# First layer norm of a transformer block: statistics and normalization of the next tile ahead of the evictions of this one

### What does this kernel compute?

```python
def _mhsa(X, ln_g, ln_b, Wq, bq, Wk, bk, Wv, bv, Wo, bo):
    mu = jnp.mean(X, axis=-1, keepdims=True)
    var = jnp.mean(jnp.square(X - mu), axis=-1, keepdims=True)
    Xn = (X - mu) * jax.lax.rsqrt(var + EPS) * ln_g + ln_b
    Q = split_heads(Xn @ Wq + bq)          # 16 heads of 128
    K = split_heads(Xn @ Wk + bk)
    V = split_heads(Xn @ Wv + bv)
    scores = jnp.einsum('bhqd,bhkd->bhqk', Q, K) / jnp.sqrt(jnp.float32(D_HEAD))
    scores = jnp.where(causal, scores, jnp.float32(-jnp.inf))
    A = jax.nn.softmax(scores, axis=-1)
    AV = jnp.einsum('bhqk,bhkd->bhqd', A, V)
    return AV @ Wo + bo                    # heads joined first

x = _layernorm(x + _mhsa(x, ...))
# gate, up and down weights are 4-bit codes with scales, MLP width 16384
x = _layernorm(x + down(gelu(gate(x)) * up(x)))
```

### What does the change do?

ScalarE's loop normalizes tiles 0 and 1 in its first step and tile i+1 in step i, ahead of its evictions of the turned parts of tile i. VectorE's loop takes the statistics in the same way: of tiles 0 and 1 first, then of tile i+1 ahead of its evictions of tile i. TensorE's program, the loads, the buffers and the semaphores stay as they are.

```diff
--- before.py
+++ after.py
@@ -470,10 +470,12 @@
 
             for i in range(17):
                 if i < 16:
-                    act.wait_ge(S["ln"], i + 1)
-                    if i >= 2:
-                        act.wait_ge(S["xt"], 4 * (i - 1))
-                    normalize(XN[i % 2], XIN[i % 3], i % 2).then_inc(S["xn"], 1)
+                    for n in (0, 1) if i == 0 else (i + 1,):
+                        if n < 16:
+                            act.wait_ge(S["ln"], n + 1)
+                            if n >= 2:
+                                act.wait_ge(S["xt"], 4 * (n - 1))
+                            normalize(XN[n % 2], XIN[n % 3], n % 2).then_inc(S["xn"], 1)
                     for j in range(2, 4):
                         act.wait_ge(S["xt"], 4 * i + j + 1)
                         for k in range(4):
@@ -593,10 +595,12 @@
                               op0=OP.mult).then_inc(S["bqs"], 1)
             dve.memset(EPST, EPS).then_inc(S["bqs"], 1)
             for i in range(16):
-                dve.wait_ge(S["x%d" % (i % 3)], 16 * (i // 3 + 1))
-                if i >= 2:
-                    dve.wait_ge(S["xn"], i - 1)
-                moments(XIN[i % 3], i % 2, "ln")
+                for n in (0, 1) if i == 0 else (i + 1,):
+                    if n < 16:
+                        dve.wait_ge(S["x%d" % (n % 3)], 16 * (n // 3 + 1))
+                        if n >= 2:
+                            dve.wait_ge(S["xn"], n - 1)
+                        moments(XIN[n % 3], n % 2, "ln")
                 for j in range(2):
                     dve.wait_ge(S["xt"], 4 * i + j + 1)
                     for k in range(4):
```

### Where does the old version spend its time?

One profiled execution on the slowest core, in us unless ns is written; L12 is line 12 of the kernel. 1 busy time (PEld: TensorE's weight loads), 2 busy tenths in 40 slices (PEclk: granted clock), 3 DMA queues, 4 the chain that ended last, 5 costly groups with the idle time before them and its releaser, 6 DMA issues.

```text
span 7555.2 us, 91342 instructions; the slowest of 8 cores (7536.3 to 7555.2 us)
## 1 busy us (share of the span) xinstructions
PE 6917.3 (92%) x32896; PEld 3165.8 (42%) x32896; DVE 3610.1 (48%) x6706; ACT 1218.8 (16%) x2709; POOL 195.5 (3%) x253
## 2 busy tenths in 40 slices
PE   5777777776898999999999999999999999999999
PEld 2333333333443444444444444444444444444444
DVE  4444444445566777777777777611112221111223
ACT  5443343444210000000000000100000000000001
POOL 0000000000210000000000000000000000000000
PEclk8888889887899999999999999999999999999999
DMA  4110010003487777767778877622211122212212
GB/s 112 28 25 17 14 28 14 14 14 68 118 207 171 174 176 170 164 151 166 173 176 177 179 173 162 194 105 78 78 73 73 67 90 78 78 73 76 75 67 90
DMA packets 189940, 787.20 MB, mean 104 GB/s; under 512 B 65216, under 2 KB 73536, under 8 KB 108352
## 3 DMA queue, kind: packets, MB, share of 16 engines
q1 hardware_dynamic: 155952, 697.39, 29.6%
q0 software_dynamic: 33552, 83.97, 11.1%
HBM read 726.84 MB, written 239.08 MB: 128 GB/s over the span
## 4 chain that ended last, share of the span: by engine, by line
PE 85%; DVE 5%; DMA 4%; issue 3%; ACT 3%; DVEq 0%; SPq 0%; ACTq 0%; POOLq 0%
PE pp L408 43%; PE pp L431 23%; PE pp L263 7%; PE pp L256 4%; PE pp L362 3%; PE pp L316 2%; DVE cst L615 2%; PE pp L332 1%; DMA mem<-usc 1%; PE pp L300 1%; DMA mem<-dsc 1%; ACT mem L498 1%; ACT mem L509 1%; DVE mem L647 1%; DVE mem L742 1%
## 5 line engine op out<-in xcount | busy, mean ns | idle before, releaser
L408 PE MATMUL pp<-mem 128*128 128x512 bf16 x16384 | 3545.9, 379 | 12.6 <-DVE mem L788 12.6
L408 PEld LDWEIGHTS pp<-mem 128*128 128x128 bf16 x16384 | 1603.5, 98 | 1949.6 <-issue 20.6
L431 PE MATMUL pp<-mem 128*128 128x512 bf16 x8192 | 1780.4, 380 | 36.8 <-DVE mem L788 18.6
L431 PEld LDWEIGHTS pp<-mem 128*128 128x128 bf16 x8192 | 801.1, 98 | 1012.9 <-issue 55.6
L788 DVE TENSOR_TENSOR mem<-mem,pp 128x512 bf16<-128x512 bf16 x512 | 350.3, 686 | 1774.7 <-PE pp L408 1767.7
L558 ACT ACTIVATE mem<-pp 128x512 bf16<-128x512 f32 x512 | 305.6, 597 | 4925.7 <-PE pp L408 4738.0
L819 DVE TENSOR_TENSOR mem<-pp,mem 128x512 f32<-128x512 f32 x1024 | 702.1, 690 | 810.0 <-PE pp L431 761.4
L742 DVE SCALAR_TENSOR_TENSOR mem<-mem 128x1024 bf16<-128x1024 fp8e4 x768 | 919.2, 1221 | 158.9 <-DMA mem<-usc 61.9
L615 DVE TENSOR_REDUCE cst<-pp 128x1 f32<-128x512 f32 (+3 forms) x640 | 376.7, 607 | 797.6 <-PE pp L300 441.1
L316 PE MATMUL pp<-cst,mem 128*128 128x128 bf16 x2176 | 249.7, 242 | 406.7 <-ACT mem L509 213.0
L263 PE MATMUL pp<-mem 128*128 128x512 bf16 x2048 | 575.1, 444 | 0.0
(11 more groups left out here) (58 smaller groups left out, 2027.8 us busy)
## 6 DMA issues: line engine op xcount, KB each, us to landing
wspg<-mem SPq DMA_DIRECT2D x128, 1024.0 KB, 9.0
mem<-wspg SPq DMA_DIRECT2D x128, 1024.0 KB, 4.8
mem<-gsc SPq DMA_DIRECT2D x64, 1024.0 KB, 12.4
mem<-usc SPq DMA_DIRECT2D x64, 1024.0 KB, 12.6
mem<-dsc SPq DMA_DIRECT2D x64, 1024.0 KB, 10.9
wspd<-mem SPq DMA_DIRECT2D x64, 1024.0 KB, 7.5
mem<-wspd SPq DMA_DIRECT2D x64, 1024.0 KB, 8.9
mem<-x SPq DMA_DIRECT2D x32, 1024.0 KB, 6.8
```

Source lines behind the costliest of these rows:

```text
L408: mm = pe.matmul(out=pp[2 * m + ts][:], lhsT=WG[b % 2][m][:, kt, n2 * 128:(n2 + 1) * 128], rhs=H1T[:, kt, ts * 512:(ts + 1) * 512], start= ...
L431: mm = pe.matmul(out=pp[4 + hb][:], lhsT=INTER[:, kt, tt * 128:(tt + 1) * 128], rhs=WD[:, kt, hb * 512:(hb + 1) * 512], start=(kt == 0), s ...
```

### What were the times without the change?

| what | value |
|---|---|
| time, median of 3 runs | 7579.57 us |
| lowest and highest run | 7577.85 and 7891.49 us |
| the profiled execution's own time | 7556.7 us |
| its span, slowest of 8 cores (core 5) | 7555.2 us |
| TensorE matmuls busy | 6917.3 us, 92% |
| VectorE busy | 3610.1 us, 48% |
| ScalarE busy | 1218.8 us, 16% |
| GpSimd busy | 195.5 us, 3% |
| chain that ended last | PE 85%, DVE 5%, DMA 4%, issue 3%, ACT 3% |
| 80 to 100 us: PE, DVE, ACT busy | 12.45, 10.88, 12.09 us of 20 |
| 80 to 100 us: granted TensorE clock | 0.83 |

### What happened to the run time?

New time over old: 0.992, so faster.

| what | before | after |
|---|---|---|
| time of the executions compared | 7577.85, 7579.57, 7580.56 us | 7518.26, 7519.07 us |
| ratio, 95% interval | | 0.992 (0.9891 to 0.9949) |
| spans of the 8 cores, profiled execution | 7536.3 to 7555.2 us | 7475.3 to 7517.5 us |
| first score product of attention, over the cores | 211.0 to 214.0 us | 153.5 to 156.1 us |
| first product of the MLP, over the cores | 2174.5 to 2178.5 us | 2116.1 to 2125.7 us |

A forecast was written before the change was run, and what follows sets the result against it. A serial chain through ScalarE and TensorE was taken to bound the first 200 us, TensorE the rest. Plain periods' 32 us plus K and Q periods' 12 us made a 44 us gain: 7536 us, range 7520 to 7560 us.

The forecast's parts named there:

- the sum: First 200 us: 32 us from plain periods plus 12 us from K and Q periods, 44 us given back.
- Both of its terms: First 200 us: about 3.2 us for each of ten plain periods, and 4.1 us for each of three with K and Q.
- the start: First tiles: an estimated 3 us lost at the second tile, about 5 us won before tile 2 is turned.
- No work added, a chain moved off TensorE's path: First 200 us: no work added or removed; normalizing leaves TensorE's path, where TensorE idled 4.00 us before a turn.
- A plain period of 6.9 us, bound by ScalarE: Tiles with a V fill alone: ScalarE's own work bounds the period at some 6.9 us, against 10.19 us before.
- 4.1 us for each K and Q period: Three periods with K and Q fills: each becomes bound by TensorE and gives back its 4.1 us of idle time.
- The loads of x as the danger: First 200 us: x loads, due every 7 us, land late and hold TensorE some 4 us a tile; time 7590 us.
- The gain carries to the end: After the first stage: TensorE bounds the kernel, so the 44 us gain should last to the end.

### Why was the prediction wrong?

The prediction was 7536 us, in a range of 7520 to 7560 us; the measured time was 7518.26 and 7519.07 us. The direction and the mechanism were right. The step that failed is the sum: it gave the stage 44 us, and the stage gave back 58 us. Both of its terms and the start were too small. The fast end of the range lay 1 to 2 us above the measured times.

**The main cause of the measured gain** is that the normalization of a tile (3.2 us on ScalarE) and its statistics (3 us on VectorE) no longer stand between two turns of TensorE. The period of a plain tile fell from 10.19 to 6.33 us, and attention started 58 us earlier, at 155.72 instead of 214.03 us on one core. It needed both halves. With ScalarE's new order alone attention started only 3 to 5 us earlier, as the next statistics still stood behind VectorE's evictions, a loop of 9.71 us; with VectorE's alone nothing was won, 7561.75 us beside 7552.38 us of the kernel before.

**No work added, a chain moved off TensorE's path.** Right: the busy times moved by 0.2% or less, and TensorE's waits for the normalized tile fell from 86.8 us in the stage to 30.1 us; 16.0 us came back as short waits for ScalarE's evictions.

**A plain period of 6.9 us, bound by ScalarE.** The forecast was 3.25 us of normalization, 2.90 us of evictions and 0.60 us of fill eviction, 6.9 us with gaps. The bound was right: ScalarE had no wait in it. The size was 0.6 us too long (6.33 us measured), so the period gave back 3.86 us and not 3.2 us. I had added up durations and gaps of instructions that overlap: from start to start the three steps took 3.11, 2.74 and 0.48 us after. In a plain tile of that trace the first eviction starts at 74.97 us, and the normalization before it ends at 72.97 + 2.09 = 75.06 us. The Trainium skill's page "ScalarE: Activation LUTs", section "What ACT_TABLE_LOAD costs", says that back-to-back activations overlap by about 93 ns; this pair of rows, 90 ns, agrees.

**4.1 us for each K and Q period.** The forecast was that TensorE bounds a period with K and Q fills and that its idle time is all that comes back. This was the second term that was too small. TensorE bound these periods, as said, but with its idle time gone its granted clock rose from 0.83 to 1.00 (60 to 100 us) and the V fill fell from 5.30 to 3.61 us; no term of the sum held that. From V fill to V fill the period fell from 17.21 to 11.25 us, by 6.0 us. Where the V fill happened to stay at 5.30 us it fell to 12.93 us, by 4.3 us, close to the forecast. Four tiles with one K and one Q fill took 47.83 us before (from 80.58 to 128.41 us) and 30.27 us after (64.74 to 95.01 us), a gain of 17.6 us where the sum had 3 x 3.2 + 4.1 = 13.7 us. From the turn of tile 2 to that of tile 15 the two terms gave 44 us; the traces show 153.94 - 99.03 = 54.9 us (42.60 to 196.54 us before, 38.97 to 138.00 us after), 10.9 us more.

**The clock is an extra, not the cause.** With the order of before, and 14 unread products behind each tile's fills that brought most V fills to 3.62 us, the plain period only fell to 9.71 us and attention started 3 to 4 us earlier, or 6 to 9 us on a core whose granted clock was 1.00 throughout. Once VectorE's part was added to that, the period was 8.51 us and attention started 20 us earlier; the rest, down to 6.33 us and 58 us earlier, came with ScalarE's part.

**The start takes some of it.** I had 3 us lost at the second tile and 5 us won before tile 2 is turned. The 3 us did not show: the second tile was turned at 31.06 us after and at 31.25 us before. The lead at the turn of tile 2 was 3.6 us on that core, where the two together make 2 us, and the sum of 44 us left both out. So the start is 3.6 us of what the sum missed.

**The loads of x as the danger.** The way to a loss that I had named was that the loads of x, due every 7 us, land late. They did so only at the start: on core 5 VectorE waited for x three times from 30 to 50 us, 2.8 us in all. From there to 156 us it never did, with 141 GB/s moved at a DMA share of 0.39 from 60 to 80 us.

**The gain carries to the end.** In the main right. The MLP started 58 us earlier, 2119.4 instead of 2177.4 us on one core. Its own length was not constant, 5348.6 to 5367.2 us on the cores before and 5348.7 to 5387.0 us after, so what is seen at the end was 60 us in the timed executions, 38 us between the slowest cores of the two profiled ones, and 39 to 47 us when both kernels ran again later. The last lies around the forecast of 44 us by chance, as attention started as early there as the first time, at 153.5 to 156.0 us. With a delay that put the MLP's start back to 2173 to 2177 us it still took 5366 to 5395 us, so the earlier start is not shown to lengthen it. The cause of this spread was not found. It is no smaller than the 17 us by which the prediction missed, and a range of 7520 to 7560 us around a gain of 44 us was too narrow on its fast side for that alone.

### What carries over to other kernels?

When several engines hand a tile round, write down every loop that leads from one turn to the next, with its length, and not only the one that the waits show: here loops of 10.19 and 9.71 us lay side by side, so a change that cut one of them was worth at most 0.5 us a plain tile, and one that cut both 3.9 us. An eviction that waits for TensorE belongs behind the work for the next tile that needs nothing from TensorE. When such a change takes away TensorE's idle time, price its products at the full clock, from a stretch of the same trace where it was granted.

### What did the runs show of the hardware?

With 14 products that nobody reads in each 4 us gap of the kernel before, the granted clock from 60 to 200 us had a mean of 0.95 to 1.00 on cores 0 to 5 (0.81 on the other two), against 0.84 to 0.87 without them on all cores, and a V fill took 3.62 us instead of 5.30 us. In the changed kernel real work does the same: 1.00 from 60 to 100 us on core 5, though 0.91 from 100 to 120 us.

The MLP's length on cores with a mean granted clock of 0.956 to 0.960 ran from 5348.6 to 5395.4 us over the profiles of before, of the changed kernel and of it with a delay, though its program was the same in all of them. A difference of 10 us in a kernel of this length is better read from the stage that was changed than from the total.
